# Group-wise reads of tile numbers and places, stores in two lots, and a mirrored order of TensorE's work in every second pair

### What is the reference?

```python
e = (edge_attr @ We).reshape(-1, H, C)
kj = k[src] + e
vj = v[src] + e
logits = jnp.einsum('ehc,ehc->eh', q[dst], kj) / np.sqrt(C)
m = segment_max(logits, dst, num_segments=n)
ex = jnp.exp(logits - m[dst])
denom = segment_sum(ex, dst, num_segments=n)
a = ex / (denom[dst] + 1e-16)
agg = segment_sum(vj * a[:, :, None], dst, num_segments=n)
```

### What does the change do?

The numbers of a group's ten tiles (SyncE) and ten windows (five queries ahead on TensorE, five on ScalarE) are read by one call per group. The target rows of a group come in one DMA in place of two, and a group's sums are stored in two DMAs (three pairs, two pairs) in place of five. On TensorE a pair with `pair_slot` 0 keeps the order features, queries, sums; one with `pair_slot` 1 takes sums, queries, features. The turns of logits and maxima move with them, and on VectorE the first product of a group of even parity stands ahead of the scans.

```diff
+    def tiles_of(self, u):
+        return self.nc.values_load_multi_w_load_instructions(
+            self.k["slots"][0:1, 0, self.columns(u)], engines=(mybir.EngineType.SP,), min_val=0, max_val=T - 1,
+            skip_runtime_bounds_check_because="slot_rows counts at most T begins, less one, and not below 0")[1]
...
-        def window_of(eng, u, i, p):
-            col = column(u, i, p)
-            col = slice(col, col + 1) if isinstance(u, int) else ds(col, 1)
-            return eng.value_load(k["slots"][0:1, 1, col], min_val=0, max_val=NW - 1)
+        def places_from(engine, u, first, n):
+            lo = u * G + first
+            col = slice(lo, lo + n) if isinstance(u, int) else ds(lo, n)
+            return nc.values_load_multi_w_load_instructions(
+                k["slots"][0:1, 1, col], engines=(engine,), min_val=0, max_val=NW - 1,
+                skip_runtime_bounds_check_because="a slot less its tile is at least 0 and below NW by slot_rows")[1]
...
-            def store(u, par, p):
-                sp.wait_ge(s_res, u * PAIRS + (p + 1))
-                lo = u * (G * WIN) + 2 * p * WIN
-                rows = tables["part"][lo:lo + P] if isinstance(u, int) else tables["part"][ds(lo, P)]
-                sp.dma_start(rows, res[:, par, p]).then_inc(s_st[par], 16)
+            def store(u, par, p0, p1):
+                sp.wait_ge(s_res, u * PAIRS + p1)
+                lo, n = u * (G * WIN) + p0 * P, (p1 - p0) * P
+                rows = tables["part"][lo:lo + n] if isinstance(u, int) else tables["part"][ds(lo, n)]
+                sp.dma_start(rows.rearrange("(p q) r -> q p r", q=P), res[:, par, p0:p1]).then_inc(s_st[par], 16)
...
-                if has_c:
-                    turn_maxima(u)
+                places = None
                 for p in range(PAIRS):
-                    if has_a and p + 2 < PAIRS:
-                        features(u, par, half2, p + 2)
-                    elif has_a and not is_last(u):
-                        features(u + 1, 1 - par, half2 + par, p + 2 - PAIRS)
-                    if has_a and p + 1 < PAIRS:
-                        queries(u, par, p + 1)
-                    elif has_a:
-                        turn_logits(u, par)
-                        if not is_last(u):
-                            queries(u + 1, 1 - par, 0)
-                    if has_c and p:
-                        sums(u - 1, 1 - par, p - 1)
-                    elif has_c and not early(u, 2):
-                        sums(u - 2, par, PAIRS - 1)
+                    if pair_slot(par, p) == 0:
+                        features_ahead(u, par, half2, p, has_a)
+                        if has_a and p == 0:
+                            places = places_ahead(u)
+                        if has_a and p + 1 == PAIRS:
+                            turn_logits(u, par)
+                        if has_c and p == 0:
+                            turn_maxima(u)
+                        queries_ahead(u, par, p, has_a, places)
+                        sums_behind(u, par, p, has_c)
+                    else:
+                        sums_behind(u, par, p, has_c)
+                        if has_c and p == 0:
+                            turn_maxima(u)
+                        if has_a and p == 0:
+                            places = places_ahead(u)
+                        queries_ahead(u, par, p, has_a, places)
+                        features_ahead(u, par, half2, p, has_a)
+                        if has_a and p + 1 == PAIRS:
+                            turn_logits(u, par)
+
+            def places_ahead(u):
+                return places_from(mybir.EngineType.PE, u, 1, PAIRS - 1 if is_last(u) else G)
...
+                if has_a and par == 0:
+                    product(u, par, 0)
                 if has_c:
                     scan(u, False)
                     scan(u, True)
-                if has_a:
+                if has_a and par == 1:
                     product(u, par, 0)
```

More of the change, by code:

```diff
@@ L174, in column, with columns, index, features @@
         return u * G + i * PAIRS + p
-    def tile_of(self, sp, u, i, p):
-        col = self.column(u, i, p)
-        col = slice(col, col + 1) if isinstance(u, int) else ds(col, 1)
-        return sp.value_load(self.k["slots"][0:1, 0, col], min_val=0, max_val=T - 1)
-    def rows_of_nodes(self, sp, u, par):
-        for i in range(2):
[L183 to L194, removed]
+    def columns(self, u):
+        return slice(u * G, (u + 1) * G) if isinstance(u, int) else ds(u * G, G)
+    def tiles_of(self, u):
+        return self.nc.values_load_multi_w_load_instructions(
+            self.k["slots"][0:1, 0, self.columns(u)], engines=(mybir.EngineType.SP,), min_val=0, max_val=T - 1,
+            skip_runtime_bounds_check_because="slot_rows counts at most T begins, less one, and not below 0")[1]
+    def rows_of_nodes(self, sp, u, par):
+        rows = self.tables["local"][self.columns(u)].rearrange("(i q) e -> i (q e)", i=2)
+        sp.dma_start(self.drow[:, par].rearrange("p q e -> p (q e)"),
+                     rows[:, None].to_broadcast([2, WIN, PAIRS * P])).then_inc(self.s_dr[par], 16)
+    def index(self, sp, u, par):
+        sp.dma_start(self.si[:, par], self.k["src_col"][:, self.columns(u)]).then_inc(self.s_index[par], 16)
+    def features(self, sp, par, p, tiles):
+        for i in range(2):
+            t = tiles[self.column(0, i, p)]
             sp.dma_start(self.ft[:, par, i, p],
@@ L202, in first_group @@
             self.rows_of_nodes(sp, 0, 0)
-        self.features(sp, 0, 0, p)
+            self.first_tiles = self.tiles_of(0)
+        self.features(sp, 0, p, self.first_tiles)
 def setup_and_first(nc, a, tables, k, loads):
@@ L821, in stage @@
                 if has_c and not early(u, 2):
-                    for p in range(PAIRS - 2, PAIRS):
-                        store(u - 2, par, p)
+                    store(u - 2, par, PAIRS - 2, PAIRS)
                 if has_c:
-                    for p in range(PAIRS - 2):
-                        store(u - 1, 1 - par, p)
+                    store(u - 1, 1 - par, 0, PAIRS - 2)
             def load_next(u, par):
@@ L830, in load_next @@
                 loads.rows_of_nodes(sp, u + 1, 1 - par)
+                tiles = loads.tiles_of(u + 1)
                 for p in range(PAIRS):
-                    loads.features(sp, u + 1, 1 - par, p)
+                    loads.features(sp, 1 - par, p, tiles)
             stages(sp, stage)
-            for p in range(PAIRS - 2, PAIRS):
-                store(HALVES - 1, 1, p)
+            store(HALVES - 1, 1, PAIRS - 2, PAIRS)
             for i in range(2):
-                sp.wait_ge(s_st[i], 16 * PAIRS * (HALVES // 2))
+                sp.wait_ge(s_st[i], 16 * 2 * (HALVES // 2))
         @block.gpsimd
@@ L873, in features, with queries @@
                 mm.then_inc(s_e, 1)
-            def queries(u, par, p):
+            def queries(u, par, p, window):
                 pair = u * PAIRS + p
-                window = window_of(te, u, 0, p)
                 if p == 0:
@@ L920, in stage @@
                         features(0, 0, 0, p)
-                    queries(0, 0, 0)
-                if has_c:
-                    turn_maxima(u)
+                    queries(0, 0, 0, places_from(mybir.EngineType.PE, 0, 0, 1)[0])
+                places = None
                 for p in range(PAIRS):
-                    if has_a and p + 2 < PAIRS:
-                        features(u, par, half2, p + 2)
-                    elif has_a and not is_last(u):
-                        features(u + 1, 1 - par, half2 + par, p + 2 - PAIRS)
-                    if has_a and p + 1 < PAIRS:
-                        queries(u, par, p + 1)
-                    elif has_a:
-                        turn_logits(u, par)
-                        if not is_last(u):
-                            queries(u + 1, 1 - par, 0)
-                    if has_c and p:
-                        sums(u - 1, 1 - par, p - 1)
-                    elif has_c and not early(u, 2):
-                        sums(u - 2, par, PAIRS - 1)
+                    if pair_slot(par, p) == 0:
[18 more added lines that the diff above has]
+                            turn_logits(u, par)
@@ new lines, in places_ahead, with features_ahead, queries_ahead @@
+            def places_ahead(u):
+                return places_from(mybir.EngineType.PE, u, 1, PAIRS - 1 if is_last(u) else G)
+            def features_ahead(u, par, half2, p, has_a):
+                if has_a and p + 2 < PAIRS:
+                    features(u, par, half2, p + 2)
+                elif has_a and not is_last(u):
+                    features(u + 1, 1 - par, half2 + par, p + 2 - PAIRS)
+            def queries_ahead(u, par, p, has_a, places):
+                if has_a and p + 1 < PAIRS:
+                    queries(u, par, p + 1, places[p])
+                elif has_a and not is_last(u):
+                    queries(u + 1, 1 - par, 0, places[G - 1])
```

(25 more changed lines are left out.)

### Where does the old version spend its time?

The page is one execution under the profiler, slowest core; times in us unless marked ns, Lnnn a source line. Parts: engine busy times, 40 slices in busy tenths (PEclk is TensorE's granted clock), DMA queues, the critical chain, the costliest instruction groups (busy, mean ns, idle before and its releaser), DMA issues. The chain is left out here.

```text
span 2364.4 us, 52767 instructions
## 1 busy us (share of the span) xinstructions
PE 1964.9 (83%) x9157; PEld 1202.6 (51%) x9158; DVE 1675.8 (71%) x2842; ACT 1363.9 (58%) x4886; POOL 1224.0 (52%) x1259
## 2 busy tenths in 40 slices
PE   6889999999999995688999999999999501499994
PEld 2355555555555553234555555555555301466663
DVE  7678888888888884686888888888888446622221
ACT  2238887787878784123788888887878401021110
POOL 4256565565656560444565655665655063055553
PEclk9999999999999995899999999999999555599998
DMA  5678888888888883467888888888888476133333
GB/s 169 174 213 255 253 255 247 253 253 251 253 251 249 251 255 114 126 198 211 241 252 256 253 255 251 256 252 252 251 249 257 141 209 188 39 55 53 55 55 85
DMA packets 346600, 480.98 MB, mean 203 GB/s; under 512 B 65992, under 2 KB 279697, under 8 KB 346484
## 3 DMA queue, kind: packets, MB, share of 16 engines
q0 software_dynamic: 87648, 238.07, 37.8%
q1 hardware_dynamic: 258900, 242.35, 32.7%
HBM read 402.70 MB, written 97.79 MB: 212 GB/s over the span
## 5 line engine op out<-in xcount | busy, mean ns | idle before, releaser
L852 POOL DMA_INDIRECT e_work<-kv_table,e_si x880 | 900.7, 1023 | 618.1 <-PE e_ps_s L899 409.3
L871 PE MATMUL e_ps_e<-e_we,e_ft 112*128 112x256 f32 x3520 | 885.7, 395 | 24.8 <-PEq L492 10.6
L950 ACT ACTIVATE e_work<-e_work 128x64 f32<-128x64 f32 x3520 | 888.4, 335 | 11.5
L871 PEld LDWEIGHTS e_ps_e<-e_we,e_ft 112*128 112x128 f32 x3520 | 638.8, 191 | 241.7 <-issue 156.4
L1007 DVE TENSOR_TENSOR e_work<-e_work,e_ps_e 128x1024 f32<-128x1024 f32 x440 | 535.2, 1216 | 28.3 <-DMA e_work<-kv_table,e_si 27.0
L1018 DVE TENSOR_TENSOR e_prod<-e_work,e_ps_q 128x512 f32<-128x512 f32 x440 | 301.6, 685 | 160.6 <-issue 119.3
L884 PE MATMUL e_ps_q<-q,e_hotT 64*128 x880 | 306.0, 428 | 67.8 <-issue 66.5
L899 PE MATMUL e_ps_s<-e_work,e_seg 128*64 128x264 f32 x1760 | 298.7, 418 | 12.2 <-issue 12.2
L887 PE MATMUL e_ps_q<-e_q_odd,e_hotT 64*128 64x256 f32 x880 | 306.4, 428 | 0.0
L1025 DVE TENSOR_REDUCE e_lg<-e_prod 128x8 f32<-128x512 f32 x440 | 300.0, 682 | 3.0
L968 ACT COPY e_q_odd<-q 64x256 f32 x440 | 176.8, 402 | 212.9 <-issue 184.4
(11 more groups left out here) (260 smaller groups left out, 1678.1 us busy)
## 6 DMA issues: line engine op xcount, KB each, us to landing
e_ft<-in_ft SPq DMA_DIRECT2D x880, 112.0 KB
partials<-e_res SPq DMA_DIRECT2D x440, 132.0 KB
e_drow<-local_dst SPq DMA_DIRECT2D x176, 80.0 KB
e_work<-kv_table,e_si POOLq DMA_INDIRECT x880
kv_table<-first_outs SPq DMA_DIRECT2D x25, 256.0 KB
skip<-skip_table SPq DMA_DIRECT2D x2, 3200.0 KB, 14.6
kv_table<-middle_outs SPq DMA_DIRECT2D x25, 256.0 KB
w<-in_w1x SPq DMA_DIRECT2D x8, 512.0 KB
```

Source lines behind the costliest of these rows:

```text
L852: nc.gpsimd.indirect_dma_start(work[:, par, i, p, KAT:SLOT], None, tables["kv"], bass.IndirectOffsetOnAxis(si[:, par, g:g + 1], 0), bounds ...
L871: mm = nc.tensor.matmul(ps_e[:, pair_slot(par, p), i], ft[:, par, i, p, c], we[:, c], start=(c == 0), stop=(c == 1))
L950: mul = nc.scalar.activation(row[:, h * HW:h * HW + C], row[:, VAT + h * C:VAT + (h + 1) * C], ACT.Copy, scale=row[:, h * HW + C:(h + 1) * ...
```

### How fast was the old version?

| quantity | value |
|---|---|
| time, median of 3 runs (lowest to highest) | 2367.5 us (2364.96 to 2373.12) |
| profiled execution: its own time, its span | 2366.24 us, 2364.4 us |
| busy share of the span: PE, PEld, DVE, ACT, POOL | 83%, 51%, 71%, 58%, 52% |
| in most slices of the edge passes, in tenths: PE, DVE, ACT, DMA | 9 or more, 8, 8, 8 |
| granted TensorE clock there | 0.9 or more of full speed |
| in the whole span, HBM | 402.70 MB read, 97.79 MB written |

### What happened to the run time?

Slower: a run takes 12.2% more time than it did.

The changed kernel takes 2656.1 us (median of 4 runs, 2646.79 to 2663.6) beside 2366.5 us for the kernel before on the same chip: ratio 1.122, interval 1.117 to 1.127, so 290 us slower. The profiled execution spans 2661.8 us.

A forecast was written before the change was run, and what follows sets the result against it. The prediction took TensorE to bound the edge passes. From 2367 us it took 44 for fewer changes of kind and 26 for place reads, and added 15 for near-query waits: 2312 us, range 2262 to 2368.

The forecast's parts named there:

- Reads of places cost little, and the group's read stands behind other work: Reads ahead of queries: hidden inside pairs, 52 us behind turns of the logits; reading per group gains half, 26 us.
- The slow case: Near queries in the edge passes: VectorE busy, product 0.35 us late per double pair, 77 us, giving 2400; slower had chance 0.17.
- Two changes of kind fall away, 44 us: TensorE's mirrored order: two of six changes between features, queries and sums vanish, about 0.2 us in each of 220 double pairs.
- 15 us for waits of the near queries: TensorE's near queries start 1.7 us apart, the product freeing their one buffer ends after 1.5 us; 15 us of waits added.
- Fewer stores and reads on SyncE lie off the path: SyncE and ScalarE: fewer stores and reads were taken to lie off the path, with no term in the sum.

### Why was the prediction wrong?

The forecast was 2312 us, a gain of 55; the kernel took 2656 us, a loss of 290. The main cause is that TensorE and ScalarE each read ten places in one piece, at a point where the mirrored order has left TensorE almost no work to hide it. The mirrored order alone took 2438 us, 74 more than the kernel before; with the group reads of places added it took 2632 us, 194 more. Of these 194, by the traces, about one third is idle time of TensorE, and two thirds are the same matmuls running longer while the granted clock went from 0.98 to 0.88. SyncE's part (one read of ten tile numbers, one DMA of target rows, two stores) costs 99 us by itself, but only 24 on top of the other two. Why it costs less there is not shown; VectorE's waits for gathers were 42.1 us of 500 with it alone and 15.8 in the full change.

**Reads of places cost little, and the group's read stands behind other work: the step that failed.** The prediction counted a gain of 26 us, half of a gap of 0.59 us ahead of the queries behind each turn of the logits, and gave the group read no length. (The 0.59 us was one row; over 500 us of the kernel before it was 23.4 us in 29 times, 0.8 each.) That gap did close: in an even stage of the trace after, such queries start 0.2 us behind the start of the turn. A longer one opened elsewhere. A read of one place took 0.31 us, and inside a pair it was hidden; the read of ten takes 2.43 us on TensorE and 2.50 on ScalarE, in one piece. That is 0.24 us per value read, but 0.49 per value used, since each engine uses only five of its ten: per group the cost on TensorE's queue rose from five times 0.31, or 1.5 us in pieces, to 2.43. In odd stages of the mirrored order only the turn of the maxima and two pairs' sums stand ahead of it, about 1.3 us of work, and TensorE idles 2.63 us. The prediction named exactly this, "behind little of it" in odd groups, and did not price it. The Trainium skill, Runtime: NRT & Kernel Launch, section Instruction fetch mechanics, puts such a register load at about 200 ns per register even in bulk, there for reads from HBM. The trace here, with the values in SBUF, agrees in kind with 0.24 us on TensorE and 0.25 on ScalarE; SyncE's reads of ten took 1.33 to 2.48 us, 0.13 to 0.25 per value.

**Two engines hold the same place.** TensorE needs its own place and ScalarE's copy of the odd window, and the sums need ScalarE's weighing. With TensorE's reads alone put back the kernel took 2648 us, with ScalarE's alone 2664, with both 2530. With TensorE's alone put back, TensorE waited 41.2 us of 500 for the weighing, where it had waited 16.8. An experiment that undoes one of two parallel causes reads as if it were no cause.

**The clock was in no term.** The slow case of the prediction priced waits only, 77 us. In the full change every idle stretch of 1.3 to 2.7 us in 500 us was followed by features at the 1.2 GHz level for a part of the way: sixteen records took 5.4 to 5.9 us, not 3.72. The Trainium skill, TensorE: Matmul & The Clock Gate, section What's actually happening, says that the throttled state is the default and that activity lifts it. The trace agrees, with 0.50 granted after the gap and 1.00 later. The fall is not certain behind every gap: with the mirrored order alone, 14 gaps of 1.34 us were followed by 5.24 to 5.41 us in 6 cases and by 3.72 in 8.

**Two changes of kind fall away, 44 us: right in mechanism and larger than said, but given back.** In the run with the order alone the second eight feature records take 1.73 us (3.72 less 1.99) and not 1.92, the second four sum records 0.44 (1.11 less 0.67) and not 0.60: 0.35 us in two pairs, 77 us if all 220 double pairs save it, where 0.2 us was estimated. But from features to features two pairs took 6.31 us there, and 6.30 before.

**15 us for waits of the near queries: mis-sized, and the larger wait was missed.** Near queries follow the queries before them with only sums between, and the two share one buffer, which VectorE's product frees. The prediction had the product end 1.5 us after the queries before start, and the near ones start 1.7 us after them. In the run with the order alone the product did end after 1.5 us, but the near queries started after 2.0. They idle 0.28 to 0.33 us, some 66 us at one in two pairs, about what the adjacent kinds save; the profile names no releaser for this wait, so that the product causes it is not shown. The slow case had priced 0.35 us in two pairs, which is near this size by luck: it had VectorE busy and the product late, and VectorE was idle ahead of a product that came on time. And in even stages the first sums of a group now come right behind the last ones of the group before. ScalarE weighs their values between the turn of the maxima and these sums: the old order left it 5.9 us, the mirrored one asks after 1.9, and TensorE idles 1.34 us. With that one pair put back in the old order, out of the five mirrored ones of two stages (single reads of places, SyncE's part in place), 82 us came back (2530 to 2448), and the rest of the mirrored order was then 18 us faster than the old one under the same SyncE code. Which of the other pairs gains, and whether they gain without SyncE's part, was not tried. The order as it was written loses 74 us.

**Fewer stores and reads on SyncE lie off the path: wrong.** SyncE's part alone took 2466 us, 99 more than the kernel before. Without a read between them ten feature loads leave 0.5 us apart and not 1.1. With the read of tile numbers as the only change the kernel loses 45 us, and VectorE's waits for gathers rise from 3.2 to 22.4 us in 500; with all of SyncE's part they are 42.1. The other 54 us come with the larger stores and the single DMA of target rows, untold apart. The Trainium skill, DMA: Bandwidth & Descriptors, section Queues, rings and completion order, says that each DMA engine takes turns between its queues packet by packet. By that rule a denser queue of loads would take turns from the gathers, which fits these waits, though no run here watches the packets.

Open stay: what the group reads cost in the old order without SyncE's part (beside it they cost 2470 against 2466 us, and VectorE waits for gathers in both); what a read of only the five places in use would cost; what VectorE's moved first product does, which was only tried with the order; and the clock's share, which is read from the traces and was not set by an experiment.

### What carries over to other kernels?

Price a batched register read by the values that it reads, used or not, and not as one instruction, and ask at each place what work the engine has queued ahead of it; a short wait per step that hides is worth more than a long one that stands bare. When an order is mirrored for one engine, list for every step how far its producers now lie ahead, on all engines, and count on more than the gap itself: here 1.6 us more idle time of TensorE per group came with 1.6 us more busy time for the same matmuls. A slow issuer can be spacing DMAs that others need room between: before it is made faster, look at which transfers its burst will meet.

### What did the runs show of the hardware?

- A read of register values from SBUF grows with their number, nearly in proportion on TensorE and ScalarE: 0.31 us for one on TensorE, 2.43 us for ten; 0.28 and 2.50 us on ScalarE. On SyncE it was 0.27 us for one and 1.33 to 2.48 for ten.
- The granted clock fell to 0.50 behind idle stretches of 1.4 and 2.6 us inside a loop that kept TensorE busy otherwise. Behind gaps of 1.34 us in the run with the order alone it fell at times: sixteen records took 5.24 to 5.41 us in 6 of 14 cases and 3.72 in the others.
- A change between features, queries and sums on TensorE costs: features behind features save 0.19 us, sums behind sums 0.16 us.
- Ten loads of 112 KB issued 0.5 us apart in place of 1.1 raised VectorE's waits for gathers from 3.2 to 22.4 us in 500, and the kernel's time by 45 us.
